# First attention: keys in eight tiles of 128, with token 0 handled apart

**Trace summary.** The page is one execution under the profiler, slowest core; times in us unless marked ns, Lnnn a source line. Parts: engine busy times, 40 slices in busy tenths (PEclk is TensorE's granted clock), DMA queues, the critical chain, the costliest instruction groups (busy, mean ns, idle before and its releaser), DMA issues. The chain is left out here.

```text
span 1110.1 us, 17167 instructions; the slowest of 8 cores (1104.8 to 1110.1 us)
## 1 busy us (share of the span) xinstructions
PE 940.3 (85%) x5316; PEld 696.9 (63%) x5316; DVE 820.6 (74%) x3390; ACT 698.8 (63%) x1106; POOL 206.0 (19%) x296
## 2 busy tenths in 40 slices
PE   2689999999989999999889998984668447899896
PEld 2567887878767777777667766661346334555554
DVE  1365555667996779987999898957996569777761
ACT  0288888789977888888878876851323122455453
POOL 0000000002223134234413432331564000000000
PEclk9889999999999999999999998997778658899898
DMA  4332111111121221111111111000000100000000
GB/s 116 77 90 64 39 26 26 27 41 37 33 62 38 61 64 26 27 26 26 26 27 27 27 26 26 1 1 1 1 1 4 22 5 0 1 1 1 1 7 13
DMA packets 40696, 31.22 MB, mean 28 GB/s; under 512 B 16579, under 2 KB 40222, under 8 KB 40606
## 3 DMA queue, kind: packets, MB, share of 16 engines
q1 hardware_dynamic: 39302, 29.02, 11.6%
q10 hardware_dynamic: 1304, 1.11, 0.3%
HBM read 4.36 MB, written 0.52 MB: 4 GB/s over the span
## 5 line engine op out<-in xcount | busy, mean ns | idle before, releaser
L1655 PE MATMUL ps<-pt_whole,v_all 114*128 114x342 f32 x864 | 279.1, 459 | 0.0
L1655 PEld LDWEIGHTS ps<-pt_whole,v_all 114*128 114x128 f32 x864 | 162.3, 195 | 67.9 <-issue 5.4
L1310 DVE CUSTOM_DVE_ANT_0 rings<-rings 114x1025 f32<-114x1025 f32 x144 | 182.5, 1267 | 5.0
L800 ACT ACTIVATE rings<-ps 114x1026 f32<-114x1026 f32 (+1 forms) x146 | 149.9, 1027 | 52.5 <-PE ps L1655 28.6
L800 ACT ACTIVATE pt_whole<-ps 114x1026 f32<-114x1026 f32 x144 | 148.2, 1029 | 52.0 <-PE ps L1903 49.5
L940 ACT ACTIVATE rings<-rings,rowmax 114x1025 f32<-114x1025 f32 x144 | 166.2, 1154 | 17.9 <-DVE rowmax L1310 17.6
L1903 PEld LDWEIGHTS ps<-ident,rings 114*114 114x114 f32 x1296 | 137.3, 135 | 37.2 <-issue 22.1
L1903 PE MATMUL ps<-ident,rings 114*114 114x114 f32 x1296 | 150.3, 261 | 0.0
L1307 DVE TENSOR_SCALAR rings<-rings 114x1025 f32<-114x1025 f32 x144 | 102.4, 711 | 45.4 <-ACT rings L800 30.9
L1039 ACT ACTIVATE big<-ps 114x684 f32<-114x684 f32 (+1 forms) x108 | 74.9, 739 | 90.8 <-PE ps L1655 90.6
L1655 PE MATMUL ps<-k_all,q_high 128*114 128x342 f32 x432 | 113.3, 371 | 5.3 <-DMA q_rest<-pair_rest 5.1
(11 more groups left out here) (272 smaller groups left out, 1500.7 us busy)
## 6 DMA issues: line engine op xcount, KB each, us to landing
q_high<-pair_high SPq DMA_DIRECT2D x96, 85.5 KB, 2.1
q_rest<-pair_rest SPq DMA_DIRECT2D x96, 85.5 KB, 2.2
k_all<-pair_high SPq DMA_DIRECT2D x48, 85.5 KB, 2.1
k_all<-pair_rest SPq DMA_DIRECT2D x48, 85.5 KB, 2.2
base<-in_position_table SPq DMA_DIRECT2D x1, 513.0 KB
w_vo<-in_L_attn_Wv ACTq DMA_DIRECT2D x1, 512.0 KB
w_o<-in_L_attn_Wo ACTq DMA_DIRECT2D x1, 512.0 KB
routes<-in_L_ffn_W_q SPq DMA_DIRECT2D x2, 256.0 KB
```

Source lines behind the costliest of these rows:

```text
L800: return nc.scalar.activation(dst, src, ACT.Copy)
L1310: nc.vector.tensor_tensor_reduce(out=mring[:, s % 3, 0:SEQ], in0=ring[:, s % 2, 0:SEQ], in1=mring[:, s % 3, 0:SEQ], scale=-1.0 / math.sqrt ...
L1655: return nc.tensor.matmul(out_, lhsT, rhs, start=start, stop=stop)
```

**Starting point.**

| what | value |
|---|---|
| measured time, median of 3 | 1110.62 us |
| profiled execution, its own time | 1112.01 us |
| its span, slowest core | 1110.1 us (cores 1104.8 to 1110.1) |
| TensorE matmul busy | 940.3 us, 85% |
| VectorE busy | 820.6 us, 74% |
| ScalarE busy | 698.8 us, 63% |
| GpSimd busy | 206.0 us, 19% |

**Computes.**

```python
h = _L0_tok_ref(x, L0_tok_W)                                # (8, 1024, 128)
h = jnp.concatenate([broadcast(cls_tok), h], axis=1)        # (8, 1025, 128)
h = h + _L0_attn_ref(_layernorm(h), Wq, Wk, Wv, Wo, bo, gamma, beta)
h = h + _L0_ffn_ref(_layernorm(h), ...)                     # product-key lookup, top 16 of 8 heads
h = h + _L1_attn_ref(_layernorm(h), L1_attn_kernel)
h = h + _L1_ffn_ref(_layernorm(h), ...)                     # routed grouped attention

def _L0_attn_ref(x, Wq, Wk, Wv, Wo, bo, gamma, beta):       # H = 8 heads, K = 64
    q = (x @ Wq).reshape(b, s, H, K)
    k = (x @ Wk).reshape(b, s, H, K)
    v = (x @ Wv).reshape(b, s, H, D)
    scores = jnp.einsum('bqhk,bshk->hbqs', q, k) / np.sqrt(K)
    scores = jnp.where(scores == 0, -1000000000.0, scores)
    att = jax.nn.softmax(scores, axis=-1)
    o = jnp.einsum('hbqs,bshd->bqhd', att, v).reshape(b, s, H * D)
    y = o @ Wo + bo + x
    return layernorm(y, eps=1e-6) * gamma + beta
```

**Change tried.** Of the 1025 keys, 1 to 1024 now form eight tiles of 128, which fill all partitions; key 0 leaves the main products. Per slot there are eight transpositions (of 114 x 128) in place of nine (of 114 x 114), per chunk eight value products in place of nine, and the copy of the transposed probabilities moves 912 columns in place of 1026. The value projections make eight tiles of 128 keys per head. Scores, mask, exponential and row sums are as before, over all 1025 keys.

For key 0, each row of probabilities is stored two words further on than the one three slots earlier, so that the first column of each stays behind (the "kept weights"). Once per block of 342 queries, VectorE scales these 3 x 8 weights by the reciprocals of the row sums, TensorE transposes them, ScalarE copies them out, TensorE multiplies them with the values of token 0 of all heads (contraction over 8 heads), and VectorE adds the 114 x 384 result to the block's sum. The values of token 0 are made once per image by eight accumulated products. The reciprocals of all chunks are now taken in one place, one for one as before.

```diff
--- before.py
+++ after.py
@@ -72,6 +72,10 @@
 TOKENS_STEP = 1
 LAST_SLOTS = 12
 GELU_SLOT = 101
+KEYS = 128
+KT = (SEQ - 1) // KEYS
+MASK_ROW = SP + 2 * IMAGES * CHUNKS
+FIRST_VALUES = (24, 95)
 OWN_WEIGHTS = 126
 OWN_WEIGHTS_T = (127, 128, 129)
 OWN_EXPERTS = (130, 132, 133)
@@ -96,6 +100,16 @@
 def post_slot(g):
 
     return PHASE * (g + 1) + 7
+
+
+def first_key_slot(g):
+
+    return PHASE * (g + 1) + 4
+
+
+def first_bank(g):
+
+    return 5 if g < GROUPS - 1 else 6
 
 
 def look_slot(g):
@@ -358,9 +372,22 @@
         rst_h = sb("rst_h", [T, 1, NT])
         mv_y = sb("mv_y", [T, NT, 2])
         rst_y = sb("rst_y", [T, 1, NT])
-        rings = sb("rings", [T, 5, SP])
-        ring = rings[:, 0:2, :]
-        mring = rings[:, 2:5, :]
+        rings = sb("rings", [T, 2 * SP + 3 * MASK_ROW])
+        ring = rings[:, 0:2 * SP].rearrange("p (r w) -> p r w", r=2)
+        mask_rows = rings[:, 2 * SP:].rearrange("p (r w) -> p r w", r=3)
+
+        def mrow(u):
+
+            return mask_rows[:, u % 3, 2 * (u // 3):2 * (u // 3) + SEQ]
+
+        def first_key(g):
+
+            return mask_rows[:, :, 2 * H0 * g:2 * H0 * (g + 1)].rearrange("p j (h a) -> p j h a", a=2)[:, :, :, 0]
+
+        first_over = sb("first_over", [T, 3, H0])
+        first_T = sb("first_T", [H0, CH])
+        first_token = sb("first_token", [D, H0, H0 + 1])
+        first_value = sb("first_value", [H0, IMAGES, D])
         xinT = ring[0:F, 0, :]
         spare = xin[:].rearrange("p t f -> p (t f)")
         own_stats = spare[:, 0:6 * NT].rearrange("p (t n) -> p t n", t=NT)
...
@@ -387,12 +414,12 @@
         big, o = place("big", 0, [128, 17424])
 
         k_all, o = place("k_all", 0, [128, H0, SP], FR)
-        v_all, o = place("v_all", o, [T, H0, NT, D])
+        v_all, o = place("v_all", o, [KEYS, H0, KT, D])
         q_high, o = place("q_high", o, [128, 4, CH], FR)
         q_rest, o = place("q_rest", o, [128, 4, CH], FR)
         pair_rest, o = place("pair_rest", o, [128, STAGED, CH], FR)
         pair_high = nc.alloc_sbuf_tensor_at("pair_high", [128, STAGED, CH], FR, offset=nc.lookup_mloc(base_).addr)
-        pt_whole, o = place("pt_whole", o, [T, 2, NT * CH])
+        pt_whole, o = place("pt_whole", o, [KEYS, 2, KT * CH])
         xnT_peer, o = place("xnT_peer", o, [D, SP])
         w_vT = chosen[:, 0:H0 * D].rearrange("p (h n) -> p h n", h=H0)
 
...
@@ -675,8 +710,8 @@
             nc.gpsimd.memset(marks[:], 0.0)
             nc.gpsimd.memset(ident[:], 0.0)
             nc.gpsimd.memset(sum_row[:], 0.0)
-            nc.gpsimd.memset(ones1[:], 1.0)
-            nc.gpsimd.memset(mring[:, :, SEQ:SP], 0.0).then_inc(pool_setup, 1)
+            nc.gpsimd.memset(first_token[:], 0.0)
+            nc.gpsimd.memset(ones1[:], 1.0).then_inc(pool_setup, 1)
             pool.wait_ge(pool_setup, 1)
             nc.gpsimd.affine_select(out=ident[:], in_=ident[:], compare_op=ALU.not_equal, fill=1.0,
                                     base=0, pattern=[[-1, 128]], channel_multiplier=1)
@@ -859,7 +894,7 @@
                 def values_out(cc):
 
                     at = 3 * cc % UNITS
-                    act.wait_ge(over_sums_ready, cc - SCALED + 1)
+                    act.wait_ge(over_sums_ready, cc + 1)
                     act.wait_ge(oproj_done, cc + 1)
                     if cc > SCALED:
                         act.wait_ge(values_added, cc - SCALED)
@@ -914,8 +949,8 @@
                     if kind == "v":
                         if n >= H0:
                             act.wait_ge(pv_done, 2 * H0 + n - H0 + 1)
-                        copy(v_all[:, n % H0, 3 * c:3 * c + 3, :].rearrange("p t d -> p (t d)"),
-                             bank[0:T, 0:3 * D]).then_inc(high_done, 1)
+                        tiles = v_all[:, n % H0, 3 * c:min(3 * c + 3, KT), :].rearrange("p t d -> p (t d)")
+                        copy(tiles, bank[:, 0:tiles.shape[1]]).then_inc(high_done, 1)
                     else:
                         staged = pairs_before(i)
                         if staged >= STAGED:
@@ -937,7 +972,7 @@
                     u = s - 1
                     if 0 <= u < STREAM:
                         act.wait_ge(masked, u + 1)
-                        nc.scalar.activation(mring[:, u % 3, 0:SEQ], mring[:, u % 3, 0:SEQ], ACT.Exp,
+                        nc.scalar.activation(mrow(u), mrow(u), ACT.Exp,
                                              bias=rowmax[:, u % UNITS:u % UNITS + 1], scale=-1.0,
                                              accum_out=rowsum[:, u % UNITS:u % UNITS + 1]).then_inc(prob_ready, 1)
                     c = (s - 8) // 3
@@ -954,11 +989,19 @@
                         act.wait_ge(probT_ps, u + 1)
                         if j == 0 and c >= 2:
                             act.wait_ge(pv_done, c - 1)
-                        dst = pt_whole[:, c % 2, :].rearrange("p (i k q) -> p i k q", i=NC, k=3)
+                        dst = pt_whole[:, c % 2, :].rearrange("p (i k q) -> p i k q", i=2, k=4)
                         copy(dst[:, :, :, T * j:T * (j + 1)],
-                             banks(3, 3, T, CH).rearrange("p i (k q) -> p i k q", k=3)).then_inc(probT_sb, 1)
+                             banks(3, 2, KEYS, 4 * T).rearrange("p i (k q) -> p i k q", k=4)).then_inc(probT_sb, 1)
                     for i in jobs_at(s, 2):
                         high_part(i)
+                    if s in FIRST_VALUES:
+                        n = FIRST_VALUES.index(s)
+                        act.wait_ge(first_value_ps, n + 1)
+                        copy(first_value[:, n, :], ps[0:H0, 5 * BANK:5 * BANK + D]).then_inc(first_value_sb, 1)
+                    for g in range(GROUPS):
+                        if s == first_key_slot(g):
+                            act.wait_ge(first_T_ps, g + 1)
+                            copy(first_T[:], ps[0:H0, 5 * BANK:5 * BANK + CH]).then_inc(first_T_sb, 1)
                     for t in look_exps(s):
                         look_exp(t)
                     if s == GELU_SLOT:
@@ -1231,6 +1274,12 @@
                         dve.wait_ge(y_added, through)
                     else:
                         dve.wait_ge(values_added, through - SCALED)
+                    dve.wait_ge(first_ps, g + 1)
+                    tiles = of(sum_).rearrange("p t d -> p (t d)")
+                    at = first_bank(g) * BANK
+                    nc.vector.tensor_tensor(tiles, ps[0:T, at:at + 3 * D], tiles,
+                                            ALU.add).then_inc(first_added, 1)
+                    dve.wait_ge(first_added, g + 1)
                 else:
                     dve.wait_ge(dve_seq, post_done[g])
                 if k == 0 or k == 17:
@@ -1273,10 +1322,26 @@
                         rest(i)
                 for s in range(STREAM + LAST_SLOTS):
                     early = s // 3 - 2
-                    if s % 3 == 0 and SCALED <= early < ALL_CHUNKS:
+                    if s % 3 == 0 and 0 <= early < ALL_CHUNKS:
                         at = 3 * early % UNITS
                         dve.wait_ge(prob_ready, 3 * early + 3)
                         nc.vector.reciprocal(rrec[:, at:at + 3], rowsum[:, at:at + 3]).then_inc(over_sums_ready, 1)
+                        if early % H0 == H0 - 1:
+                            g = early // H0
+                            over = rrec[:, PHASE * (g % NC):PHASE * (g % NC + 1)].rearrange("p (h j) -> p j h", j=3)
+                            dve.wait_ge(over_sums_ready, early + 1)
+                            if g >= 1:
+                                dve.wait_ge(first_T_ps, g)
+                            nc.vector.tensor_tensor(first_over[:], first_key(g), over,
+                                                    ALU.mult).then_inc(first_over_ready, 1)
+                    if s + 1 in FIRST_VALUES:
+                        n = FIRST_VALUES.index(s + 1)
+                        if n == 1:
+                            dve.wait_ge(tokens_sb, NC)
+                            dve.wait_ge(first_value_ps, 1)
+                        src = (xnT, xnT_peer)[n]
+                        nc.vector.tensor_copy(first_token[:, :, 0], src[:, 0:1].broadcast_to([D, H0])
+                                              ).then_inc(first_token_ready, 1)
                     for t, step in look_steps(s):
                         look_step(t, step)
                     for g, k in post_steps(s, 0):
@@ -1289,7 +1354,6 @@
                     cc = s // 3 - 3
                     if s % 3 == 0 and 0 <= cc < SCALED:
                         at = 3 * cc % UNITS
-                        link(nc.vector.reciprocal(rrec[:, at:at + 3], rowsum[:, at:at + 3]))
                         dve.wait_ge(oproj_done, cc + 1)
                         c = block_of(cc)[1]
                         for j in range(3):
@@ -1304,11 +1368,11 @@
                         dve.wait_ge(score_sb, s + 1)
                         if s >= 3:
                             dve.wait_ge(probT_ps, s - 2)
```

(73 more changed lines are left out.)

**Forecast.** TensorE was taken to bound the first attention's stream, sharing the second half with VectorE. Its 32 us net saving, counted fully where TensorE is at 99 and roughly half late, gave about 23 us: 1088 us, range 1076 to 1101.

**After the run.** Run time went down by 0.86%.

The changed kernel takes 1100.94 us (median of 4 runs, 1099.83 to 1102.04), the kernel before 1110.27 us beside it: 9.3 us less, ratio 0.9914 (95% interval 0.9900 to 0.9929). The forecast was 1088, 22 us less.

What follows compares the result with a forecast made beforehand.

Steps and rivals of the forecast that it cites:

- net saving of 32 us: TensorE in the first attention's stream: gross saving of 43 us less added work of 7 and 4 us.
- the value products: TensorE, per chunk: one key tile less per three slots saves two instructions, 0.21 us per slot, 30 us over 144 slots.
- the value projections: TensorE: two instructions of 0.137 us fewer for each of 16 heads and images, 4 us saved.
- the transpositions: TensorE, per slot: one of nine fewer, taken as 9 us saved in all.
- the possible 17 us: One transposition less per slot saves up to 0.116 us, 17 us; nothing if each grew with its width.
- The new work for token 0: Added on TensorE: 7 us for six blocks' transpositions and products, another 4 us for the values of token 0.
- six additions more: VectorE gains nothing from the change and gets six more additions; no time was counted for them.
- the discount for VectorE: Late stream: VectorE at 92.5 of 100 us would reach about 97, so roughly half the saving counts; about 23 us in all.

**Why the prediction was wrong in size.**

The forecast was 1088 us, 22 us less; measured were 1100.94 against 1110.27 us, 9.3 us less (ratio 0.9914, 0.9900 to 0.9929). The direction was right, the gain is less than half of the forecast one, and the time lies at the upper edge of the range of 1076 to 1101.

**The sum of the work on TensorE came out, in part by errors that cancel.** A net saving of 32 us had been worked out, and its busy time fell from 940.3 to 908.9 us, by 31.4, on the slowest cores and by 29.1 in the median core. By the medians of the eight cores the value products gave 26.9 us for the 30 reckoned and the value projections 2.2 for 4, but the transpositions 13.4 for 9. For these, half of the possible 17 us had been taken, in case each grew with its width, but eight of them take 0.94 us where nine took 1.04. The width went to the side that is loaded, where the median load grew from 134 ns for 114 columns to 140 ns for 128, hidden under the products. "TensorE: Matmul & The Clock Gate" of the Trainium skill, section "LDWEIGHTS (loading the stationary operand)", says that a load's time follows its columns and not the contraction depth; by that rule only the hidden load grows here. The trace agrees in direction on the columns, and on the depth: a load of 128 columns took 140 ns at a depth of 114 and 139 ns at a depth of 64.

**The new work for token 0 was priced about right, too.** 11 us had been reckoned; it takes 12 us of TensorE. With all of it left out of the changed kernel 7.0 us came back, 4.1 of 4.7 us in the first half of the stream and 3.3 of 6.0 in the second, so it never cost more than its own duration on TensorE, as the prediction had it. What the prediction put at nothing is the same work's share on VectorE, named there as "six additions more": with the scalings and a copy of 0.99 us it is 3.5 us in the second half, where VectorE sets the pace. The 3.3 us that came back there would fit this share, but 3.0 us also came back without the mask pass, so it isn't shown which engine's part of the work costs the time.

**The step that failed is the discount for VectorE.** The prediction counted the full saving where TensorE was busy for 99 of 100 us, and roughly half in the late part, because VectorE was at 92.5 of 100 us there and a slot 5% shorter would push it to 97. The full saving was not had even in the first half: in the first 72 of the stream's 144 slots TensorE's busy time fell by 17.2 us and the time by 11.1. In slots 72 to 143, where half was expected, the time rose by 2.4 us while TensorE's busy time fell by 10.2 (both by the medians of the eight cores). With all the work for token 0 left out this half was still only 0.9 us shorter than before the change. VectorE did not go to 97: it stayed at 91.75 of 100 us, and that was its pace already. It works in program order, with mask, lookup and normalisation unevenly spread over the slots; in heavy slots the others wait for its row extreme, in light ones it waits itself (in slots 72 to 143 of the kernel before, on its slowest core, 14.0 us for GpSimd, 6.5 us for ScalarE's copies of the projections, 4.4 us for its copies of the scores), so its idle 8% are not room that the heavy slots can use. ScalarE's wait for the row extreme in this half rose from 15.6 to 22.0 us.

**Main cause, shown by runs.** VectorE paces the second half, so TensorE's saving becomes idle time there. With VectorE's mask pass left out of both kernels, the change is worth 22.0 us in place of 9.3 (1083.63 to 1061.64 us), and slots 72 to 143 shorten by 7.0 us where they had lengthened by 2.4. With the lookup's search on VectorE cut to one head of eight in both, it is worth 16.6 us (1087.83 to 1071.27), and these slots shorten by 5.7. In the kernel before alone, leaving out the mask pass takes 20.9 of its 25.6 us out of the second half, where VectorE, and not TensorE at 92.0, had set the pace. The same holds at the end of the first half: slots 48 to 71 became 2.8 us shorter for 6.0 us less of busy TensorE, and 5.9 for 6.5 without the mask pass.

**A second step was missing: longer gaps cost clock.** In slot 86 TensorE's wait grew from 0.84 to 2.50 us, the granted clock was 0.58 in the 2 us behind it, and three groups of matmuls took 4.9 us in place of 2.8. Summed over slots 72 to 143, the stretches at the lower level (1.2 GHz) grew from 16.6 to 23.9 us in the median core; at half rate that is up to 3.7 us more for the same work, an estimate. This and VectorE's 3.5 us of new work are each large enough for a half that has less work on TensorE and became 2.4 us longer; which of them it was isn't shown. No run changed the clock alone, and with VectorE relieved these stretches shrank too, to 3.4 us in both kernels without the mask pass and to 6.8 us in both with the lighter lookup: part of what those runs gave back may be clock. The section "What's actually happening" of the same page of the Trainium skill says that the lower clock is the state at rest and that activity releases it; the rows behind the 2.50 us gap agree: TensorE worked on without a pause, and the clock, still 0.57 in the second 2 us, was 1.00 in the third.

**What stays open.** With VectorE relieved (no mask pass) the two halves still give 13.3 and 7.0 us for 16.5 and 13.0 us less of busy TensorE, and leaving out the 12 us of token-0 work as well gave only 6.6 us, where 9 to 13 had been expected of a TensorE that sets the pace everywhere. In the first half TensorE's waits for VectorE's low parts of the projections, whose one PSUM bank must be emptied by ScalarE and VectorE before the next job, grew from 5.3 to 8.9 us. That this bank is what holds the rest was not tried. It would bear on slots 0 to 47 above all, where the time fell by 8.3 us for 11.1 us less of busy TensorE, and by 7.4 for 9.9 without the mask pass.

**What to carry to other kernels.**

Before a saving is counted on one engine, cut the stage at its slots and ask in each part which engine the others wait for: an engine in program order at 92% with uneven work can be the pace already, and half a discount is then too small. In stretches that one engine paces, work taken off the other is worth little until both are lightened, as the same change was worth 9.3 us with the full lookup and 16.6 with the lighter one, and small work added to the first may cost its full time. And count the gaps: a wait that grows on TensorE can bring a slower clock for the matmuls behind it.

**What the runs showed of the hardware.**

A transposition whose loaded side grew from 114 to 128 columns took the same time (0.116 and 0.118 us), as did a value product with 128 in place of 114 rows (0.315 us). ScalarE's copy fell from 1.03 to 0.94 us as its columns went from 1026 to 912, with 128 partitions in place of 114. The transpositions' loads took 87 ns for 8 columns, 134 for 114 and 140 for 128 (medians). Behind a wait of TensorE of 2.50 us in a stretch that kept it busy for 91 of 100 us, the granted clock was 0.58 and 0.57 in the next 4 us and 1.00 in the 2 us after.
